# Eight-sequence transformer layer on one core: the second group's first projections in the PSUM banks of later stages, and its batches' splits placed differently

## What was changed

Group 1's transposes go to bank Y and run in the start, right after group 0's projections; group 0's values go to bank S2a in block -6; group 1's four projection products go to S2b, PV, S2a and Y in block -5, with new semaphores. ACT and DVE read them from there (`spare_x_read`, `spare_v_read`, `spare_rope_read`). POOL takes group 1's `xT_lo` and both splits of batch 1 in one go before block -6, and the splits of batches 2 and 3 in blocks -5, -4, -3 and -1 instead of -2, -1, 0 and 2. Group 1's gate product stays in FB. Cut of the diff: context and blank lines.

```diff
--- before.py
+++ after.py
...
 LATE_A = {
-    "G2a": {1: -4, 2: 4, 3: 12},
-    "G3a": {1: -2, 2: 6, 3: 15},
+    "G2a": {2: 4, 3: 12},
+    "G3a": {2: 6, 3: 15},
     "T1": {0: 5, 1: 9, 2: 13, 3: 17, 4: 21, 5: 25, 6: 29, 7: 32},
     "O1": {1: 10, 3: 19, 5: 27, 6: 31, 7: 33},
-    "G1": {1: -5, 2: 3, 3: 11},
-    "G4a": {0: -5, 1: -1, 2: 8, 3: 16},
+    "G1": {2: 3, 3: 11},
+    "G4a": {1: -1, 2: 8, 3: 16},
 }
...
     "G4b": {1: -4, 2: 4, 3: 12},
-    "G2b": {1: -3, 2: 5, 3: 13},
-    "G3b": {1: -1, 2: 8, 3: 16},
+    "G2b": {2: 5, 3: 13},
+    "G3b": {2: 8, 3: 16},
     "G5": {0: -6, 1: -2, 2: 7, 3: 15},
...
 SPLIT_BLOCK = {
-    (0, 0, 1): -6, (0, 1, 1): -5,
-    (1, 0, 0): -2, (1, 0, 1): -1, (1, 1, 0): 0, (1, 1, 1): 2,
+    (1, 0, 0): -5, (1, 0, 1): -3, (1, 1, 0): -4, (1, 1, 1): -1,
     (2, 0, 0): 6, (2, 0, 1): 7, (2, 1, 0): 9, (2, 1, 1): 10,
...
         PV, FA, FB, Y = ps("PV"), ps("FA"), ps("FB"), ps("Y")
+        ROPE_BANK = (S2[1], PV, S2[0], Y)
...
         max_ld = [sem(f"max_ld{i}") for i in range(4)]
+        spare_x_ready, spare_x_read = sem("spare_x_ready"), sem("spare_x_read")
+        spare_v_ready, spare_v_read = sem("spare_v_ready"), sem("spare_v_read")
+        spare_rope_ready, spare_rope_read = sem("spare_rope_ready"), sem("spare_rope_read")
         md_ready = sem("md_ready")
...
                         pe.wait_ge(ld_gate, 16 * (1 + NTB))
-                    pe.wait_ge(fa_read, A_USE["G1", g] + 1)
+                    if g == 1:
+                        pe.wait_ge(spare_x_read, 1)
+                    else:
+                        pe.wait_ge(fa_read, A_USE["G1", g] + 1)
                     take_b((kind, g))
...
                         pe.wait_ge(ld_kones, 32)
+                        pe.wait_ge(spare_rope_read, 4)
                 if head >= 2:
...
                 if q % QB == 0:
-                    pe.wait_ge(fa_read, A_USE["G4a", b // GB] + 1)
+                    if b < GB:
+                        pe.wait_ge(spare_v_read, 1)
+                    else:
+                        pe.wait_ge(fa_read, A_USE["G4a", b // GB] + 1)
                     if b:
...
                     pe.wait_ge(down_split, n + 1)
-                if c == 0 and g:
-                    pe.wait_ge(y_copied, g)
+                if c == 0:
+                    if g:
+                        pe.wait_ge(y_copied, g)
+                    else:
+                        pe.wait_ge(spare_rope_read, 4)
                 split_product(Y[:], wd_hi[0:rows, c, :], wd_lo[0:rows, c, :], hid_hi[0:rows, n % 2, :],
                               hid_lo[0:rows, n % 2, :], c == 0, c == NCH - 1).then_inc(down_done, 1)
+            def spare_transposes():
+                for t in range(NTB):
+                    pe.wait_ge(xn_ready, NTB + t + 1)
+                    last = nc.tensor.transpose(Y[:, t * P:(t + 1) * P], xn[:, 1, t, :], ident_sb[:])
+                last.then_inc(spare_x_ready, 1)
+            def spare_values():
+                pe.wait_ge(ld_wv, 16)
+                pe.wait_ge(fa_read, A_USE["G1", 0] + 1)
+                for t in range(NTB):
+                    last = nc.tensor.matmul(S2[0][:, t * P:(t + 1) * P], xT[:, 0, t * P:(t + 1) * P], wv_sb[:],
+                                            start=True, stop=True)
+                last.then_inc(spare_v_ready, 1)
+            def spare_rope(at):
+                if at == 0:
+                    pe.wait_ge(xlo_ready, 2)
+                if ROPE_BANK[at] is S2[0]:
+                    pe.wait_ge(spare_v_read, 1)
+                if ROPE_BANK[at] is Y:
+                    pe.wait_ge(spare_x_read, 1)
+                split_product(ROPE_BANK[at][:], wqk_hi[:, at, :], wqk_lo[:, at, :],
+                              xT_hi[:, 1], xT_lo[:, 1]).then_inc(spare_rope_ready, 1)
...
                 fill_a(kind + "a", 0)
+            spare_transposes()
             fill_b("G4b", 0)
...
                         up(n, "hg")
+                    if i == 2 and n == 0:
+                        spare_values()
+                    if i == 0 and n == 1:
+                        for at in range(4):
+                            spare_rope(at)
                     if i == 0 and transposed_half(blk) is not None:
...
                     act.wait_ge(fa_ready, A_USE[kind, g] + 1)
-                    if g == 0:
-                        act.wait_ge(vx_const, 1)
                     v = FA[:].rearrange("p (t a r d) -> p t a r d", t=NTB, r=2, d=D)
...
                 if w == 0:
+                    act.wait_ge(spare_x_ready, 1)
+                    nc.scalar.activation(xT_hi[:, 1, :], Y[:], ACT.Copy)
+                    nc.scalar.activation(xT[:, 1, :], Y[:], ACT.Copy).then_inc(spare_x_read, 1)
                     read_b("G4b", 0)
...
                             read_b(kind, g)
+                    if i == 2 and n == 0:
+                        act.wait_ge(spare_v_ready, 1)
+                        act.wait_ge(vx_const, 1)
+                        v = S2[0][:].rearrange("p (t a r d) -> p t a r d", t=NTB, r=2, d=D)
+                        nc.scalar.activation(vx[:, 0, :, 0, :, 0:D], v[:, :, :, 0, :], ACT.Copy)
+                        nc.scalar.activation(vx[:, 0, :, 1, :, 2 * D:3 * D], v[:, :, :, 1, :], ACT.Copy).then_inc(spare_v_read, 1)
                     if i == 2 and 0 <= n - 1 < NCHUNKS:
...
                                       S1[use % 2].bitcast(bf16)[0:MROWS * NQ, 0:T]).then_inc(s1_read, 1)
+            def read_spare_rope(w):
+                dve.wait_ge(parts_done[1], PARTS * (1 + w))
+                for half in range(2):
+                    at = 2 * w + half
+                    dve.wait_ge(spare_rope_ready, at + 1)
+                    nc.vector.scalar_tensor_tensor(rope[:, w, half, :], ROPE_BANK[at][:], bias_sb[:, at:at + 1],
+                                                   (cos_sb, sin_sb)[half][:], ALU.add, ALU.mult).then_inc(spare_rope_read, 1)
...
                             read_a(kind, g)
+                    if i == 3 and n == 1:
+                        for w in range(2):
+                            read_spare_rope(w)
                     if 0 <= q < NBLK:
...
                 kind = ("G2", "G3")[w]
-                pool.wait_ge(fa_read, A_USE[kind + "a", g] + 1)
-                pool.wait_ge(fb_read, B_USE[kind + "b", g] + 1)
+                if g == 1:
+                    pool.wait_ge(spare_rope_read, 2 * (w + 1))
+                else:
+                    pool.wait_ge(fa_read, A_USE[kind + "a", g] + 1)
+                    pool.wait_ge(fb_read, B_USE[kind + "b", g] + 1)
                 for stage in range(SPLIT_STAGES):
...
             def xt_low(g):
-                pool.wait_ge(fa_read, A_USE["G1", g] + 1)
+                if g == 1:
+                    pool.wait_ge(spare_x_read, 1)
+                else:
+                    pool.wait_ge(fa_read, A_USE["G1", g] + 1)
                 nc.gpsimd.tensor_tensor(xT_lo[:, g % 2, :], xT[:, g % 2, :], xT_hi[:, g % 2, :].bitcast(f32),
...
+            xt_low(1)
             pool.wait_ge(parts_done[0], 2 * PARTS)
+            for w in range(2):
+                split_batch(w, 0, 1)
             for blk in range(FIRST, LAST + 1):
```

## The program it belongs to

```python
xn = _layernorm(x, axis=-1)
x = x + attn(xn) + ffn(xn)

# attn
qkv = x @ Wqkv + bqkv                      # q, k, v: (B, H, T, D)
q = q * cos + rotate_half(q) * sin
k = k * cos + rotate_half(k) * sin
probs = softmax(einsum('bhtd,bhsd->bhts', q, k) / sqrt(D))
attn = einsum('bhts,bhsd->bhtd', probs, v) @ Wout + bout

# ffn
router_logits = sigmoid(x @ gate_w + gate_b)
expert_values, expert_indices = top_k(router_logits, k=2)
expert_values = expert_values / sum(expert_values)
all_outputs = silu(x @ experts_wg) * (x @ experts_wu) @ experts_wd     # every expert
return x + mlp(x, shared_wg, shared_wu, shared_wd) + weighted_sum(all_outputs of the two)
```

## Baseline

| | |
|---|---|
| median of 3 runs | 248.81 us (248.8 to 249.73) |
| profiled execution, its own time | 249.88 us |
| span of its profile | 248.1 us |
| PE busy | 215.0 us (87%) |
| DVE busy | 182.7 us (74%) |
| POOL busy | 174.3 us (70%) |
| ACT busy | 141.9 us (57%) |
| chain that ended last: PE, POOL, DVE | 52%, 19%, 11% |

### Profiler output for the unedited kernel

How to read it: one execution, slowest core, us unless ns; L and a number is a source line. 1 busy time by engine, 2 the same in 40 slices (tenths; PEclk the granted TensorE clock), 3 DMA queues, 4 the chain that set the end, 5 groups by cost and what they waited for, 6 DMA issues and landing times.

```text
span 248.1 us, 4856 instructions
## 1 busy us (share of the span) xinstructions
PE 215.0 (87%) x1612; PEld 140.9 (57%) x1612; DVE 182.7 (74%) x400; ACT 141.9 (57%) x266; POOL 174.3 (70%) x254
## 2 busy tenths in 40 slices
PE   0474399869798999999998999999999999999973
PEld 0342255546465566666674566666766667675541
DVE  5987349958777687999976787998688878774301
ACT  2554322314565766676567476666676767667761
POOL 9184297599998757996966577879886774658622
PEclk9997769979999999999999999999999999999999
DMA  7925344520160276130565150405524640311101
GB/s 223 366 45 168 95 145 139 169 88 0 46 180 21 80 196 155 44 106 10 154 193 166 50 148 26 124 5 174 153 64 127 194 141 19 82 56 35 44 3 42
DMA packets 35954, 26.53 MB, mean 107 GB/s; under 512 B 4237, under 2 KB 30157, under 8 KB 35917
## 3 DMA queue, kind: packets, MB, share of 16 engines
q1 hardware_dynamic: 35224, 25.30, 34.4%
q10 hardware_dynamic: 704, 0.92, 1.0%
HBM read 18.53 MB, written 7.47 MB: 105 GB/s over the span
## 4 chain that ended last, share of the span: by engine, by line
PE 52%; POOL 19%; DVE 11%; issue 6%; DMA 4%; ACT 4%; SPq 3%; POOLq 0%; DVEq 0%; ACTq 0%
PE PV L515 9%; PE S2b L501 5%; POOL hid_lo L1002 4%; PE S2a L501 4%; PE S1a L487 3%; PE S1b L487 3%; POOL gu L986 3%; PE Y L374 3%; PE FB L374 3%; PE FB L376 2%; PE FB L375 2%; PE FA L374 2%; PE Y L375 2%; PE Y L376 2%; PE FA L376 2%
## 5 line engine op out<-in xcount | busy, mean ns | idle before, releaser
L1002 POOL TENSOR_TENSOR hid_lo<-gu,hid_hi 128x512 fp32r<-128x512 f32 (+1 forms) x36 | 46.1, 1281 | 25.5 <-ACT hid_hi L694 25.5
L661 ACT ACTIVATE probs<-S2b 128x512 f32<-128x512 f32 x64 | 38.2, 596 | 30.1 <-PE S2b L501 29.9
L886 DVE TENSOR_REDUCE mx<-S1a 128x2 f32<-128x512 f32 x65 | 44.4, 684 | 10.4 <-PE S1a L487 10.4
L886 DVE TENSOR_REDUCE mx<-S1b 128x2 f32<-128x512 f32 x63 | 43.0, 683 | 7.7 <-PE S1b L487 7.6
L661 ACT ACTIVATE probs<-S2a 128x512 f32<-128x512 f32 x64 | 38.4, 599 | 12.7 <-PE S2a L501 10.6
L986 POOL TENSOR_TENSOR gu<-gu,wbc 128x512 f32<-128x512 f32 x32 | 41.1, 1285 | 6.0 <-DVE gu L876 4.2
L515 PE MATMUL PV<-probs,vx 128*32 128x256 f32 x512 | 34.9, 384 | 1.7 <-ACT probs L661 1.7
L694 ACT ACTIVATE hid_hi<-gu 128x512 fp32r<-128x512 f32 (+1 forms) x36 | 22.7, 632 | 21.3 <-POOL gu L986 19.4
L895 DVE SCALAR_TENSOR_TENSOR th<-th,FA 128x512 f32<-128x512 f32 (+1 forms) x36 | 24.6, 682 | 10.8 <-ACT th L673 10.2
L673 ACT ACTIVATE th<-FA 128x512 f32<-128x512 f32 (+1 forms) x36 | 21.5, 598 | 17.0 <-PE FA L376 16.6
L876 DVE TENSOR_TENSOR gu<-FB,th 128x512 f32<-128x512 f32 (+1 forms) x36 | 24.6, 683 | 8.4 <-PE FB L376 8.3
(11 more groups left out here) (129 smaller groups left out, 435.3 us busy)
## 6 DMA issues: line engine op xcount, KB each, us to landing
wbc<-route_w SPq DMA_DIRECT2D x64, 128.0 KB, 3.0
q_hat<-q_parts SPq DMA_DIRECT2D x32, 96.0 KB, 2.6
k_hat<-k_parts SPq DMA_DIRECT2D x32, 96.0 KB, 2.7
k_parts<-parts SPq DMA_DIRECT2D x8, 192.0 KB, 2.1
q_parts<-parts SPq DMA_DIRECT2D x8, 192.0 KB, 2.2
x_sb<-in_x SPq DMA_DIRECT2D x4, 256.0 KB, 4.1
q_parts<-parts SPq DMA_DIRECT2D x8, 128.0 KB, 2.1
k_parts<-parts SPq DMA_DIRECT2D x8, 128.0 KB, 2.1
```

The costliest lines, as they stand in the source:

```text
L661: nc.scalar.activation(probs[:, head % (2 * NQ), :], S2[head % 2][:], ACT.Exp, scale=SCALE).then_inc(exp_done, 1)
L886: nc.vector.tensor_reduce(mx[:, (q // QB) % 2, (q // 2) % 2, :, q % 2, i], S1[use % 2][:].rearrange("p (t s) -> p t s", t=SB), axis=AX.X, ...
L1002: nc.gpsimd.tensor_tensor(hid_lo[0:rows, m % 2, :], gu[0:rows, m % 2, :], hid_hi[0:rows, m % 2, :].bitcast(f32), ALU.subtract).then_inc(hi ...
```

## On the chip

New time over old: 0.987, so faster.

| | before | after |
|---|---|---|
| median | 248.81 us | 245.84 us (245.49 to 246.25) |
| profiled execution, its own time | 249.88 us | 246.25 us |
| span of its profile | 248.1 us | 244.4 us |

The ratio of after to before is 0.987, with a 95% interval of 0.985 to 0.990: 3.0 us faster, where 8.3 were forecast, and outside the range of 237 to 245 us.

A forecast was written before the change was run, and what follows sets the result against it. The prediction took GpSimd to bound 47 to 78.6 us, with TensorE the next floor. The stretch shrinking by 8 us and starting 0.5 us earlier made 8.5 us less: 240.5 us, range 237 to 245 us.

The forecast's parts named there:

- GpSimd as its bound: Between 47 and 78.6 us GpSimd, busy 29.55 of 31.6 us, sets the pace; three splits leaving lower its bound by 9.5 us.
- TensorE's work as the next floor: Between 47 and 78.6 us, with GpSimd's bound near 22 us, TensorE's floor of about 23 us ends last; 8 us less.
- the splits move into idle time, and the stretch starts 0.5 us earlier: Three splits move ahead of 47 us into GpSimd's waiting time; the third route-weight load, at 46.9 us, gains 0.5 us.
- what is won at chunk 7 is won at the end: From 78.6 to 240 us TensorE is busy 157.87 of 161.40 us, so only how much earlier this begins counts.
- The late routing transpose: Twelve projection matmuls ahead of the weight transpose at 26.51 us, 0.43 us each at low clock, can delay it 3 us.
- The strongest way to the other side: Transpose delay of 3 us, splits ahead of hid_lo in blocks -5 to -3, VectorE near 29 us: about 250 us; chance 0.04.

## Looking back

### Why the prediction was wrong

Some words first. A chunk is two experts, handled in one block. GpSimd weights it by the route (`gu` by `wbc`) and later takes the low part of its result (`hid_lo`), for which the chunk's down product on TensorE waits. "The stretch" runs from the start of chunk 3's weighting to the first down product of chunk 7: 47.00 to 78.6 us in the kernel before, 49.59 to 75.95 us in the kernel after. A split is five GpSimd operations, 3.2 us together.

**The main cause of what was measured.** The gain comes from moving four splits of batches 2 and 3 to earlier blocks: with these put back, and all else of the change kept, the time is that of the kernel before (249.34 us, ratio 1.002, 0.999 to 1.005). And it is small because the splits were worth little where they had been. Cut to 8 of their 256 columns in the kernel before, which takes some 7.6 us off GpSimd, they give back only 3.5 us (245.19 us). The change, which took three whole splits out of the stretch, gave 3.0.

**What bounds the stretch.** The prediction had GpSimd as its bound, busy 29.55 of 31.6 us. That was right for the first 3.5 us that GpSimd was relieved of, and not beyond. TensorE idled 5.9 us there, and more than half of it was one wait (us in total, times, longest):

```profile
PE Y L374 <- POOL hid_lo L1002: 3.4, 2, 2.2
```

TensorE's work came out as foreseen, 22.98 us where 23 was. GpSimd's 21.97 us agrees with the forecast of 22 in part by luck. The forecast took 9.5 us off the length of 31.6 us, not off the busy time of 29.55 us; the three splits were 2.9 us of busy time each, and one more weighting, 1.3 us, fell into the stretch.

**First failing step: TensorE's work as the next floor.** The prediction let the stretch shrink by 8 us, to TensorE's 23 us, and put the waits of TensorE for other engines at nothing. They were 3.4 us, and the stretch took 26.36 us. TensorE waits 1.5 us for GpSimd's `hid_lo` and 1.9 us for VectorE's row maxima, as its waits in the kernel after show:

```profile
PE Y L377 <- POOL hid_lo L1076: 1.5, 2, 0.8
PE S1a L493 <- DVE mx L951: 1.0, 2, 0.8
PE S1a L482 <- DVE mx L951: 0.6, 1, 0.6
PE S1b L493 <- DVE mx L951: 0.3, 1, 0.3
```

VectorE, busy 25.1 of 31.6 us before, is busy 24.3 of 26.4 us after. But it is no single floor: with twelve of its reductions shortened from 0.68 to 0.28 us in the kernel before, next to the small splits, the time fell by 0 to 1 us more, and all three engines stood near 23.5 of 26.5 us. That the rest is held by the chain from engine to engine within a block is argued; which link of it holds, no run here settles.

**Second failing step: the splits move into idle time, and the stretch starts 0.5 us earlier.** This was argued from the gap of 17.9 to 29.9 us, where GpSimd worked 3.49 of 12 us. Batch 1's splits went in there. The three that left the stretch did not: they landed between 30 and 47 us, where GpSimd was busy 12.76 of 17.1 us already. They brought about 2.9 us of work each, 8.6 us in all. Batch 1's second split and `xT_lo` took 4.2 us out, and only 4.3 us had been idle. So chunk 3 began at 49.59 instead of 47.00 us, 2.6 us later.

Most of that is GpSimd's own work. Chunk 3's route weights were asked for at 44.19 us. In the kernels where GpSimd waited for them, the weighting began 3.5 us after they were asked for (43.51 and 47.00 us before the change); so they were there at about 47.7 us, an estimate from those rows. The remaining 1.9 us GpSimd was still busy. Of the 3.1 us by which the forecast of the start was off, then, about 1.9 are the splits and 1.2 the load. The two steps together: 31.6 less 26.4 is 5.2 us won, less 2.6 us at the start, leaves 2.7 us (with rounding) at chunk 7.

**From chunk 7 to the time.** The prediction took it that what is won at chunk 7 is won at the end. That holds only roughly: in the profiled executions the rest of the span took between 168.4 us (the kernel after) and 170.1 us (the four splits put back), 169.5 us in the kernel before. So 1.0 of the 3.7 us between the two spans was won behind chunk 7, which neither step explains.

**The late routing transpose.** The prediction foresaw that the twelve products would hold it back by up to 3 us, and in the profiled execution it came 3.3 us later (29.77 instead of 26.51 us), seven of the products 0.43 us apart at the lower level of the clock. GpSimd then waited 1.00 us for the first route weights. The delay depends on the clock: with the four splits put back, where the program up to there is the same but the granted clock from 17.9 to 29.9 us was 0.86 instead of 0.72, the transpose ran at 28.16 us. That kernel lost no time against the one before that can be told from noise. Putting the transpose ahead of the products made the kernel 2.1 us slower (247.91 us), since TensorE then idled 3.2 us and the splits started later. What the delay alone costs is therefore not measured.

**The strongest way to the other side** named VectorE keeping the stretch near 29 us and the splits delaying the down products. Both came in part: 26.4 us where 23 was forecast, and 2.6 us at the start. It had a chance of 0.04, and the range ended at 245 us.

**What stays open.** In every kernel here that had GpSimd free by then, with the loads in their old order, chunk 3 waited for its route weights until 46 to 47.2 us (3.48 us with the splits in their old blocks, 1.82 us with small splits in the kernel after). Asking for them earlier brought 1.3 us with the small splits, but its four runs went with their clocks, the profile does not show by which way, and it was not tried with full splits.

### What to carry to other kernels

A move of work off a busy engine pays only if its new place is idle at that time: count the busy time of the very stretch where the work lands, not of the gap next to it. The price of an operation on the bounding engine is not its length; cut it to almost nothing in the kernel before and time that first, since here 7.6 us of GpSimd's work were worth 3.5 us. Where three engines of a stretch are each nearly full, do not take the busiest one as the floor: here, with each above 80%, the stretch stood 1.5 to 3.0 us above it (28.04 us with VectorE at 26.56, 26.36 with VectorE at 24.31, 26.54 with VectorE at 23.57). And before two profiles are compared, compare the clock they were granted in the stretch: here the same twelve products ended 1.6 us apart, at 0.72 and at 0.86 of full speed.

### What the runs showed of the hardware

Short VectorE operations lasted as long as a GpSimd operation beside them. Timeline of the kernel before with the four splits cut to 8 columns and twelve row maxima shortened:

```profile
54.31 1.28 POOL L1002 TENSOR_TENSOR hid_lo<-gu,hid_hi 128x512 fp32r<-128x512 f32 x1
54.35 1.27 DVE L768 TENSOR_TENSOR den<-top 128x4 f32<-128x4 f32 x1
...
56.93 1.28 POOL L986 TENSOR_TENSOR gu<-gu,wbc 128x512 f32<-128x512 f32 x1
56.94 1.30 DVE L771 CAST topf<-topi 128x8 f32<-128x8 uint32 x1
```

Both VectorE operations begin just after a GpSimd one and end with it; at the start of the kernel before the same two took 0.14 and 0.17 us. The Trainium skill, "SBUF — State Buffer", section "SBUF: two separate sides", says that VectorE and GpSimd share one pair of ports as an exclusive lock. Whichever starts first holds it for its whole instruction, and the other is blocked; this concerns VectorE operations in a two-port mode, and those with two SBUF inputs against a GpSimd operation that reads SBUF. The trace agrees: both lasted until the GpSimd operation's end, 1.27 and 1.30 us. That the second one, a cast with one input, ran in a two-port mode is not shown. The change has a case of its own: `xT_lo` on GpSimd now runs in the start beside VectorE's `rest`.

```profile
17.65 1.46 POOL L1032 TENSOR_TENSOR xT_lo<-xT,xT_hi 128x512 fp32r<-128x512 f32 x1
17.89 1.83 DVE L262 TENSOR_TENSOR rest<-rope,parts 128x256 f32<-128x256 f32 x2
```

In the kernel before the two `rest` took 0.41 and 0.42 us. The first tanh began at 22.04 instead of 21.00 us, and VectorE's busy time over the whole kernel rose from 182.7 to 186.1 us with the same 400 instructions; the two `rest` are 1.0 us of that rise. The blocked time shows as busy time, not as a wait. No run separates what this collision costs the kernel.
